# Second layer's first attention: paired score products, the terrace scores in two banks, and a shared bank for the turned terrace

### Which function is being tuned?

```python
q, k, v = (hidden_states @ W.T).reshape(b, L, H, Dh)   # Wq, Wk, Wv
scores = einsum('bhnm', q, k) / sqrt(Dh)
scores = where(causal, scores, -inf)
scores_t = where(causal & (same or previous segment), scores, -inf)
out_t = softmax(scores_t) @ v                            # the "terrace"
att = softmax(scores)
pcs = (att * exp(index_decays)) summed over the rows of each segment
w = decayed running sum of pcs over segments, then w / (w.sum(-1) + 1e-5)
kv = einsum('bhrs,bshd,bshe->brhde', w, k, v)
out_lin = einsum('brlhd,brhde->bhrle', q, kv)
y = (tw * out_t + (1 - tw) * out_lin) @ Wc.T             # tw = sigmoid(terrace_mix)
```

### What was edited?

The scores of two heads are now emitted together: both masks, then both score products, the even head's on rows 0 to 63 and the odd head's on rows 64 to 127. The terrace scores of even heads lie in bank 3 and those of odd heads in bank 4, and all sixteen of their products follow each other, where before there were two runs with a wait of TensorE for its own first run (`t_half`) between them and with the transposes in between. The transposed terrace moves to the bank that the first pieces use (now 5), the weighted sums to bank 6. The loops of the three engines are reordered: the terrace scores and their maxima come first in a group, ScalarE takes two heads' exponentials and then their two terrace exponentials, twice. What is left out of the diff below only replaces bank numbers 6 and 7 by the names of the pieces' banks, and the wait of the loads for `t_ready` by twice its count.

```diff
-        mask_t = sb("mask_t", [P, 2, 4, P], BF16)
+        mask_t = sb("mask_t", [P, 2, 2, P], BF16)
...
+        FIRST_PIECE, SECOND_PIECE = 5, 7
+        PIECES = (FIRST_PIECE, SECOND_PIECE)
+
+        def terrace_at(h):
+
+            return 3 + h % 2, P * (h // 2), 2 * (h % 2) + h // 2
...
-            def terrace_exps(n):
-                if n >= 2:
+            def terrace_exps(n, first):
+                if n >= 2 and first == 0:
                     act.wait_ge(ett_ready, n - 1)
                 act.wait_ge(nmax_t_ready, n + 1)
-                for h in range(4):
-                    act.activation(Et[:, n % 2, h, :], bank[:, 3, h * P:h * P + P], ACT.Exp,
-                                   bias=nmax_t[:, n % 2, h:h + 1]).then_inc(et_ready, 1)
+                for h in (first, first + 1):
+                    at, c0, m = terrace_at(h)
+                    act.activation(Et[:, n % 2, h, :], bank[:, at, c0:c0 + P], ACT.Exp,
+                                   bias=nmax_t[:, n % 2, m:m + 1]).then_inc(et_ready, 1)
...
-                act.activation(wo[:, n % 2, :], bank[:, 5, :], ACT.Copy, accum_out=wsum[:, n % 2:n % 2 + 1]).then_inc(wo_ready, 1)
+                act.activation(wo[:, n % 2, :], bank[:, 6, :], ACT.Copy, accum_out=wsum[:, n % 2:n % 2 + 1]).then_inc(wo_ready, 1)
...
-                    for h in range(4):
-                        exps(n, h)
-                    terrace_exps(n)
+                    for first in (0, 2):
+                        exps(n, first)
+                        exps(n, first + 1)
+                        terrace_exps(n, first)
...
-                dve.wait_ge(t_ready, n + 1)
-                dve.tensor_reduce(nmax_t[:, n % 2, :], bank[:, 3, :].rearrange("p (h n) -> p h n", h=4), AX.X, ALU.max,
+                dve.wait_ge(t_ready, 2 * n + 2)
+                dve.tensor_reduce(nmax_t[:, n % 2, :], bank[:, 3:5, 0:2 * P].rearrange("p a (h n) -> p a h n", h=2), AX.X, ALU.max,
                                  negate=True).then_inc(nmax_t_ready, 1)
...
-                dve.tensor_copy(EtT[:, n % 2, :, :].rearrange("p h n -> p (h n)"), bank[:, 4, :]).then_inc(EtT_ready, 1)
+                dve.tensor_copy(EtT[:, n % 2, :, :].rearrange("p h n -> p (h n)"), bank[:, FIRST_PIECE, :]).then_inc(EtT_ready, 1)
...
-                    maxima(n, 1)
+                    terrace_maxima(n)
                     maxima(n, 2)
-                    terrace_maxima(n)
+                    maxima(n, 3)
                 if 1 <= n <= GN:
                     keep_EtT(n - 1)
-                if 0 <= n < GN:
-                    maxima(n, 3)
...
                     maxima(n + 1, 0)
+                    maxima(n + 1, 1)
...
-            def scores(n, h):
+
+            def scores(n, first):
+
                 b, hq, i = place(n)
-                u, keys, pair = 4 * n + h, (i + 1) * P, 2 * hq + h // 2
-                part = slice(64 * (h % 2), 64 * (h % 2) + 64)
-                if n == 0 and h == 0:
-                    pe.wait_ge(mask_ready, 12)
+                keys = (i + 1) * P
+                heads = (first, first + 1)
+                if n == 0 and first == 0:
+                    pe.wait_ge(mask_ready, 6)
                     pe.wait_ge(mask_made, 3)
-                if i == 0 and hq % 2 == 0 and h == 0:
+                if i == 0 and hq % 2 == 0 and first == 0:
                     pe.wait_ge(q_loaded[hq // 2], 128 * (b + 1))
                     pe.wait_ge(k_loaded[hq // 2], 128 * (b + 1))
-                if u >= 3:
-                    pe.wait_ge(e_ready, u - 2)
-                pe.matmul(bank[:, u % 3, keys - P:keys], ident_b[:, :], mask[:, :], start=True, stop=False, skip_group_check=True)
-                pe.matmul(bank[:, u % 3, 0:keys], QS[part, pair, i * P:i * P + P], KS[part, pair, 0:keys], start=False, stop=True,
-                          skip_group_check=True).then_inc(s_ready, 1)
-
-            def terrace_scores(n, odd):
+                for h in heads:
+                    u = 4 * n + h
+                    if u >= 3:
+                        pe.wait_ge(e_ready, u - 2)
+                    pe.matmul(bank[:, u % 3, keys - P:keys], ident_b[:, :], mask[:, :], start=True, stop=False, skip_group_check=True)
+                for h in heads:
+                    u, pair = 4 * n + h, 2 * hq + h // 2
+                    part = slice(64 * (h % 2), 64 * (h % 2) + 64)
+                    pe.matmul(bank[:, u % 3, 0:keys], QS[part, pair, i * P:i * P + P], KS[part, pair, 0:keys], start=False, stop=True,
+                              skip_group_check=True).then_inc(s_ready, 1)
+
+            def terrace_scores(n):
 
                 b, hq, i = place(n)
-                if not odd:
-                    if n >= 1:
-                        pe.wait_ge(et_ready, 4 * n)
-                    pe.matmul(bank[:, 3, :], ident_b[:, :], mask_t[:, 0 if i == 0 else 1, :, :].rearrange("p h n -> p (h n)"),
+                if n >= 1:
+                    pe.wait_ge(et_ready, 4 * n)
+                for odd in range(2):
+                    pe.matmul(bank[:, 3 + odd, 0:2 * P], ident_b[:, :],
+                              mask_t[:, 0 if i == 0 else 1, 0:2, :].rearrange("p h n -> p (h n)"),
                               start=True, stop=False, skip_group_check=True)
-                else:
-                    pe.wait_ge(t_half, n + 1)
-                part = slice(64 * odd, 64 * odd + 64)
-                for h, seg in itertools.product((odd, 2 + odd), range(2)):
+                for h, seg in itertools.product(range(4), range(2)):
+                    part = slice(64 * (h % 2), 64 * (h % 2) + 64)
                     pair, k0 = 2 * hq + h // 2, i * P - (SEG if seg == 0 and i > 0 else 0)
-                    j = pe.matmul(bank[SEG * seg:SEG * seg + SEG, 3, h * P:h * P + P],
+                    at, c0, _ = terrace_at(h)
+                    j = pe.matmul(bank[SEG * seg:SEG * seg + SEG, at, c0:c0 + P],
                                   QS[part, pair, i * P + SEG * seg:i * P + SEG * seg + SEG].bitcast(F32), KS[part, pair, k0:k0 + P].bitcast(F32),
                                   start=False, stop=True, skip_group_check=True)
-                j.then_inc(t_ready if odd else t_half, 1)
+                    if h >= 2 and seg == 1:
+                        j.then_inc(t_ready, 1)
 
             def turn_terrace(n):
                 pe.wait_ge(et_ready, 4 * n + 4)
-                if n >= 1:
-                    pe.wait_ge(EtT_ready, n)
+                wait_bank(FIRST_PIECE)
                 for h in range(4):
-                    i = pe.transpose(bank[:, 4, h * P:h * P + P], Et[:, n % 2, h, :], ident[:, :])
+                    i = pe.transpose(bank[:, FIRST_PIECE, h * P:h * P + P], Et[:, n % 2, h, :], ident[:, :])
                 i.then_inc(ett_ready, 1)
+                taken[FIRST_PIECE] = ((EtT_ready, n + 1),)
...
                 if 0 <= n < GN:
-                    scores(n, 1)
+                    terrace_scores(n)
                     scores(n, 2)
-                    terrace_scores(n, 0)
                 if 1 <= n <= GN:
                     turn_terrace(n - 1)
-                if 0 <= n < GN:
-                    terrace_scores(n, 1)
-                if 1 <= n <= GN:
                     weights(n - 1)
-                if 0 <= n < GN:
-                    scores(n, 3)
                 if due(n, LINEAR, 4, HQ):
                     linear(*due(n, LINEAR, 4, HQ))
                 if due(n, TURN_W, 4, HQ):

```

More of the change, by code:

```diff
@@ L1849, in keep_xT @@
                     act.wait_ge(xtp_ready, KC * b + kc + 1)
-                    act.activation(xT[:, kc, :], bank[:, 6 + kc, :], ACT.Copy).then_inc(xT_ready, 1)
+                    act.activation(xT[:, kc, :], bank[:, PIECES[kc], :], ACT.Copy).then_inc(xT_ready, 1)
             def high_parts(b, f):
@@ L1857, in high_parts @@
                     act.wait_ge(low_ready, n - 1)
-                act.activation(high[:, n % 2, :], bank[:, 6, :], ACT.Copy).then_inc(high_ready, 1)
+                act.activation(high[:, n % 2, :], bank[:, FIRST_PIECE, :], ACT.Copy).then_inc(high_ready, 1)
                 if f % 2 == 0:
@@ L1861, in high_parts @@
                         act.wait_ge(plain_written, 16 * (2 * b + f // 2))
-                    act.activation(plain[:, :], bank[:, 6, :], ACT.Copy).then_inc(plain_ready, 1)
+                    act.activation(plain[:, :], bank[:, FIRST_PIECE, :], ACT.Copy).then_inc(plain_ready, 1)
             def keep_rows(b, t):
@@ L1904, in keep_wT @@
                     act.wait_ge(A_ready, TC * (n - 1))
-                act.activation(wT[:, n % 2, :, :, :], bank[:, 7, :].rearrange("p (m h r) -> p m h r", m=TC, h=4)[:, :, :, 0:NR],
+                act.activation(wT[:, n % 2, :, :, :], bank[:, SECOND_PIECE, :].rearrange("p (m h r) -> p m h r", m=TC, h=4)[:, :, :, 0:NR],
                                ACT.Copy).then_inc(wT_ready, 1)
@@ L1912, in keep_yT @@
                     act.wait_ge(yt_ready, KC * b + kc + 1)
```

(30 more changed lines are left out.)

44 lines of the change are left out of this document (22 added, 22 removed).

### Where does the old version spend its time?

One profiled execution on the slowest core, in us unless ns is written; L12 is line 12 of the kernel. 1 busy time (PEld: TensorE's weight loads), 2 busy tenths in 40 slices (PEclk: granted clock), 3 DMA queues, 4 the chain that ended last, 5 costly groups with the idle time before them and its releaser, 6 DMA issues. The chain is left out here.

```text
span 3431.1 us, 47937 instructions
## 1 busy us (share of the span) xinstructions
PE 2863.4 (83%) x17281; PEld 1915.5 (56%) x17344; DVE 1743.5 (51%) x3032; ACT 1433.5 (42%) x2619; POOL 1162.2 (34%) x741
## 2 busy tenths in 40 slices
PE   7999998797399918999996888988988898856992
PEld 5666665465399914555554544544554554436992
DVE  3544545234256643556554566567667657622333
ACT  6867666121244403455442444434433434212540
POOL 4656555000412150111101354445554545312004
PEclk9999999897699956799877999999999999877996
DMA  4000000200578725332310100000000000014663
GB/s 145 1 1 1 1 1 1 72 0 0 169 227 236 221 68 105 71 57 53 81 20 24 37 10 19 10 7 22 7 10 7 16 7 7 7 66 142 221 208 96
DMA packets 170786, 210.55 MB, mean 61 GB/s; under 512 B 29552, under 2 KB 139120, under 8 KB 170608
## 3 DMA queue, kind: packets, MB, share of 16 engines
q1 hardware_dynamic: 162528, 191.08, 19.9%
q0 software_dynamic: 6144, 16.79, 1.5%
q10 hardware_dynamic: 1936, 0.30, 0.1%
HBM read 166.96 MB, written 38.01 MB: 60 GB/s over the span
## 5 line engine op out<-in xcount | busy, mean ns | idle before, releaser
L2426 POOL TENSOR_TENSOR c_es<-c_es,c_E 128x1024 f32<-128x1024 f32 x186 | 442.9, 2381 | 322.2 <-ACT c_E L2512 308.3
L2610 DVE TENSOR_REDUCE c_half_max<-bank 128x2 f32<-128x1024 f32 x256 | 312.3, 1220 | 183.0 <-PE bank L2796 182.0
L1470 ACT ACTIVATE e_hT<-bank,e_b1s 128x256 f32<-128x256 f32 x336 | 159.6, 475 | 359.8 <-PE bank L1496 359.8
L2512 ACT ACTIVATE c_E<-bank 128x1024 f32<-128x1024 f32 x256 | 248.8, 1023 | 132.6 <-PE bank L2822 132.6
L1506 PE MATMUL bank<-e_w2s,e_hT 128*128 128x256 f32 x1344 | 303.5, 379 | 0.0
L2835 PE MATMUL bank<-c_E,c_V 128*64 128x512 f32 x1024 | 274.9, 662 | 0.0
L1506 PEld LDWEIGHTS bank<-e_w2s,e_hT 128*128 128x128 f32 x1344 | 249.0, 190 | 30.5
L1882 ACT ACTIVATE t_E<-bank,t_nmax 128x128 f32<-128x128 f32 (+3 forms) x256 | 134.0, 533 | 253.5 <-DVE t_nmax L1997 251.1
L1830 POOL TENSOR_TENSOR t_A<-t_keys_r,t_wT 128x512 f32<-128x512 f32 x64 | 65.4, 1053 | 496.7 <-ACT t_wT L1905 496.7
L2822 PE MATMUL bank<-c_q_split,c_k_split 64*128 64x512 f32 x1536 | 220.8, 391 | 0.0
L1571 DVE TENSOR_TENSOR e_w1l<-e_w1s,e_w1h 128x2048 fp32r<-128x2048 f32 x42 | 96.3, 2292 | 237.9 <-ACT e_w1h L1462 237.9
(11 more groups left out here) (343 smaller groups left out, 6067.7 us busy)
## 6 DMA issues: line engine op xcount, KB each, us to landing
e_w1s<-in_dram SPq DMA_DIRECT2D x42, 1024.0 KB, 5.1
e_w2s<-in_dram SPq DMA_DIRECT2D x42, 1024.0 KB, 6.1
e_row<-in_dram SPq DMA_DIRECT2D x88, 128.0 KB, 5.2
e_xs<-x_slots SPq DMA_DIRECT2D x42, 256.0 KB, 3.7
y_slots<-e_o SPq DMA_DIRECT2D x42, 256.0 KB, 5.9
t_QS<-t_parts SPq DMA_DIRECT2D x64, 128.0 KB, 4.7
t_KS<-t_parts SPq DMA_DIRECT2D x64, 128.0 KB, 6.7
c_w_raw<-in_dram SPq DMA_DIRECT2D x64, 128.0 KB, 2.2
```

The source lines that it names most:

```text
L1470: act.activation(hT[:, f, :], h_bank(f), ACT.Gelu, bias=b1s[:, u, f:f + 1]).then_inc(hT_ready, 1)
L2426: pool.tensor_tensor(into, into, chunk, ALU.add).then_inc(es_ready, 1)
L2512: act.activation(E[:, m % ER, :, :], src, ACT.Exp).then_inc(e_ready, 1)
L2610: dve.tensor_reduce(half_max[:, u % 4, :], bank[:, 4:6, :], AX.X, ALU.max, negate=True).then_inc(half_ready, 1)
```

### What were the times without the change?

| what | value |
|---|---|
| median of 3 runs (lowest, highest) | 3446.22 us (3424.91, 3450.13) |
| the profiled execution: its time, its span | 3432.83 us, 3431.1 us |
| TensorE busy, whole span | 2863.4 us (83%) |
| VectorE, ScalarE busy, whole span | 1743.5 us (51%), 1433.5 us (42%) |
| 1312 to 1450 us: TensorE busy, granted clock | 129.12 of 138 us, 0.71 |
| 1450 to 1580 us: TensorE busy, granted clock | 121.24 of 130 us, 0.88 |
| 1580 to 1710 us: TensorE busy, granted clock | 120.09 of 130 us, 0.92 |
| 1710 to 1843 us: TensorE busy, granted clock | 119.85 of 133 us, 0.78 |
| 1312 to 1843 us: TensorE's waits for the terrace copy of VectorE | 13.3 us, 25 times |

### Did it help?

The kernel now needs 3.2% less time.

The changed kernel takes 3332.78 us (median of 4 runs, 3329.41 to 3334.22) against 3446.30 us (median of 4, 3424.91 to 3450.13) for the kernel before: a ratio of 0.9682, 95% interval 0.9641 to 0.9722, or 113 us less. The profiled executions have spans of 3332.1 and 3431.1 us, 99 us apart.

A forecast was written before the change was run, and what follows sets the result against it. TensorE, busy 0.92 of a 531 us stage, was taken as the bound. Some 0.9 us a group saved, 58 us in all, less 16 us lost, left 42 us: 3404 us, range 3370 to 3438.

The forecast's parts named there:

- The sum: Changed stage: some 0.9 us a group of TensorE time, 58 us in all, less 16 us lost, leaves 42 us.
- a mean granted clock of about 0.8: TensorE in the 531 us stage of 64 groups: busy 0.92, taken as the bound at this mean clock.
- The terrace's two halves become one run without the stop between them, 0.15 us more: Terrace scores: one run of 16 matmuls without the stop between halves saves 0.15 us a group.
- The pairs: Scores of two heads with 512 keys: masks first, scores side by side, about 0.7 us in place of 1.18.
- six cross-attention products in 0.86 us: Cross-attention stage: products of 64 rows and 512 columns alternating row halves, 0.14 us each, 0.29 us a pair.
- Some 0.9 us a group of TensorE time: Saving per group from score pairs and the terrace in one run, 58 us in all before losses.
- that chain: Terrace scores through maximum and exponentials to the next terrace scores: gets longer, about 5 us with TensorE work.
- the shared bank: Turned terrace, linear part and projections share one bank: TensorE waits for its copy in 16 groups, about 10 us.
- The rival: Longer exponential chain and shared bank bind every group, 0.5 us each, plus lower clock: 3475 us; slower by over 1%: 0.07.

The follow-up runs named there:

- the last kernel: New loops, score pairs taken apart, terrace even heads first, plus TensorE's wait for its own terrace products behind the whole run of sixteen: 3376.8 us, ratio 0.9813.

### Why was the prediction wrong?

The direction was right and the size was not: 42 us were forecast and 113 us came (3446.30 to 3332.78 us, ratio 0.9682). In another set of runs the changed kernel with only its terrace products in another order gained 103 us (3434.85 to 3332.26 us).

**The main cause of the measured outcome** is that the terrace score products of a group (eight matmuls, sixteen records in the trace) now stand in one run in two banks, so that the products on rows 0 to 63 and those on rows 64 to 127 overlap. With that run and the banks that go with it, but the old order of all three loops and every head's scores by themselves, the kernel took 3346.8 us where the kernel before took 3431.1 on the same chip: 84 us of the 103 to 113. With everything new but the score pairs, and the terrace halves kept apart by a wait of TensorE between them, it took 3473.4 us, 1.2% slower than the kernel before on its chip; with the same wait behind the whole run, so that the halves overlap again, 3376.8 us. The overlap is worth 97 us there, its effect through the clock included.

**The clock was held fixed.** The sum took "a mean granted clock of about 0.8" as a property of the stage. It is not: the clock of the stage rose from 0.82 to 0.91. In groups that had the full clock in both kernels the saving was 0.65 us, 42 us for 64 groups. That is the number that was forecast, but by luck, since the parts of the sum were wrong and their errors cancelled. The other 53 us of the stage fit the time that it no longer spends at the half clock (190 us of it before, 82 after; half of the difference is 54). This is the step that failed. Nothing in the forecast asked what the change would do to the 190 us; windows of 12 us over the stage before show that the clock stayed at half for up to 53 us at a time.

**The terrace was mis-sized.** "The terrace's two halves become one run without the stop between them, 0.15 us more" counted a stop and no overlap: 10 us in 64 groups. Eight records took 0.59 us, and sixteen take 0.60 us: 0.58 us a group, 37 us. With the terrace in one run and the old loops the groups at full clock were also 37 us shorter, by a measure that is good to some 20 us.

**The pairs were right by themselves and worth little in the kernel.** A pair was forecast at 0.7 us and took 0.65 with 512 keys, in place of 1.18. The price came from six cross-attention products in 0.86 us, which holds the tail of the last one: the next product there starts 0.69 us after the first, 0.23 us a pair. "Some 0.9 us a group of TensorE time" was meant to be mostly theirs, some 48 us in all (its own terms, 0.95 us with 512 keys, 0.6 us with fewer and 0.15 us for the terrace, give 0.84 us and not 0.9). With the score products taken apart again the changed kernel took 3345.3 us, 12 us more. One pair in the kernel before brought 0.25%. Once the terrace is short TensorE runs ahead of ScalarE: its wait at the masks for exponentials is 36.0 us with the pairs and 7.5 us without, and two thirds of the pairs' time went there. The forecast had named that chain and gave 16 us for it and the shared bank together.

**The shared bank** was put at 10 us. The wait of the linear part for VectorE's copy of the turned terrace shows as 7.8 us, 12 times. About right; no run took the shared bank away, so its part in the whole is not shown.

**The rival** had the lower clock on the other side: the longer chain would bind and the clock sink. Its 0.5 us in 64 groups are 32 us by themselves, 3478 us, so its 3475 us hold nothing for the clock. The chain did bind in some groups (the 36 us of waits); the clock rose. The Trainium skill, in "TensorE: Matmul & The Clock Gate", section "Part 1: The HAM clock gate", says that "the default state is throttled, and activity releases the throttle", and gives a half and a full rate as the two states. These agree with the windows here (0.50 and 1.00), but the profile's busy share does not put these kernels in the order of their clocks: 0.97 of the stage busy came with 0.74, 0.92 and 0.94 with 0.82, 0.94 with 0.93, and 0.87 with 0.91.

What stays open: why the clock follows the terrace. Every kernel with the halves overlapping and no stop had 0.91 to 0.93, every kernel with them apart 0.74 to 0.82, and one stop of 0.2 us a group came with 0.82 in its profiled execution. The reason given ahead of the run with the old loops, that more of the array is at work at once, is only argued, and the last kernel, with the halves overlapping and a clock of 0.82, does not fit it by itself. Nor was the bank layout tried without the overlap and without a wait.

### What carries over to other kernels?

Before costing a change to a TensorE-bound stage, look at the granted clock in windows of a few microseconds. Where it sits at half for tens of microseconds, do not carry the mean clock into the forecast, because a change of half a microsecond a group can bring as much again through the clock as through its own time. Compare kernels first on groups where both had the full clock, book the rest apart, and check it against the time at the half clock. Products that use half of the array's rows are to be emitted in one run with those of the other half, with no wait between, here in another bank (whether that is needed was not tried); their order within the run did not matter here.

### What did the runs show of the hardware?

- The overlap of the row halves does not need alternating issue. The four terrace matmuls of the even heads ahead of the four of the odd heads (eight records each) took 0.61 us together, and even and odd in turn 0.60 us; with a wait between the halves they took 1.30 us. The Trainium skill, "TensorEngine Tiling (Array Packing)", section "Key Properties", says that different tiles can load weights and multiply in parallel; the trace agrees, and adds that the halves overlap as well when eight records of one stand ahead of eight of the other.
- A stop of TensorE for its own products, put behind a run of sixteen records, cost 0.20 us at full clock (0.81 us to the next mask in place of 0.61).
- The kernel whose TensorE was busy for the largest share of the stage (0.97) was granted the lowest clock (0.74), though a low clock itself lengthens the products and with them the busy share. The length of the stretches at half clock, not their number, parted the kernels: the kernel before had ten, up to 53 us long, and the changed one sixteen, most of 3 to 3.5 us.
